# Five passes over a 4096 x 4096 adjacency: the products with two plain inputs moved into the loading of the strips, and narrower third and fourth passes

### What does this kernel compute?

```python
# x, h0, x2, y: (4096, 128); adj: (4096, 4096), 0/1 with ones on the diagonal
ln = lambda x: maximum(layernorm(x), 0)
# layer 0: softmax U over leaky_relu(f1_i + f2_j) where adj > 0
h = ln(x); U = softmax(where(adj > 0, leaky_relu(h @ a[:F] + (h @ a[F:]).T, 0.2), -9e15))
feat = soft_threshold(U @ h and terms of h)       # pass "a"
x = x + terms of (U @ feat), feat, h0             # pass "b"
# layer 1: a pruned adjacency; tanh(adj * adj), at most 350 entries of a row
h = ln(x); x = x + relu(new_adj @ (tanh(h @ W_proj + b_proj) @ W_gcn) + b_gcn)    # pass "1"
# layer 2: two small three-layer nets behind adj @ h and adj @ x2
h = ln(x); x = x + concat(net1(adj @ h), net2(adj @ x2)) @ Wm.T + bm              # pass "2"
# layer 3: softmax over leaky_relu(e1_i + e2_j), e2 from y; right side y
h = ln(x); att = softmax(where(adj > 0, leaky_relu(h @ a1 + (y @ a2).T), -9e15))
x = x + (0.5 * att * rowsum(adj) + 0.5 * adj) @ y                                 # pass "3"
```

### What does the change do?

- A new pass "x" runs while the strips load: the plain transposed strip times 512 columns of `RX` (`y` and `x2`, high and low parts), its sums combined by VectorE and stored to DRAM for later.
- Passes 1 and 2 keep 256 columns (the part that is computed). Their results are read from PSUM by VectorE itself; ScalarE evacuates nothing there.
- Pass a starts only when pass x has ended. Its masks are coded by VectorE during pass x (strips 0 to 11) and during pass a (strips 12 to 15).
- The right sides of passes 1 and 2 are made in SBUF, not stored and read back; half of that of pass b too. `R` becomes three parts (`RR`), and `GH` halves.
- Pass b has 256 columns a mask in place of 264. The first two strips of passes 1 and 2 run interleaved. The nets of the last strip are hooked into the first strip of pass 3, and of strips 0 and 1 VectorE codes all four chunks in pass 2.
- The prologue makes `RX` first and the other right sides on VectorE beside pass x; small loads move to the queues of ScalarE and GpSimd.

```diff
--- before.py
+++ after.py
...
+HW = 16 * RW
+LATE = 12
+LATE_PACE = [2, 2] + [1] * 12 + [0, 0]
+COMBINED = {2: (6,), 3: (7,), 4: (8,), 6: (9,), 7: (10,), 8: (11,), 10: (12,), 11: (13,)}
+EXPS_AT = (4, 4)
+F1_STRIP = 2
+HOOKS_B = (9, 11, 14)
+HOOKS_1 = (10, 14, 19)
+BANKS_A = ((2, 3), (4, 5))
+BANKS_B = ((6, 7), (0, 1))
+BANKS_1 = ((4, 5), (6, 7), (0, 1))
+BANKS_2 = ((2, 3), (0, 1))
+BANKS_3 = ((2, 3), (0, 1))
...
+        halves = RR[:].rearrange("p k n -> p (k n)")
+        RX = halves[:, 0:T * 512].rearrange("p (t c) -> p t c", c=512)
+        tiles = lambda k, n, c: RR[:, k, 0:n * c].rearrange("p (t c) -> p t c", c=c)
+        RA = tiles(0, 16, RW), tiles(2, 16, RW)
+        RB = tiles(0, 16, 512), tiles(1, 16, 512)
+        R1 = tiles(2, T, 256)
+        R2 = tiles(0, T, 256)
+        R3 = tiles(1, 16, RW), tiles(2, 16, RW)
...
-            def load_R(src, width, n, chunks, used=None):
-                dst = R[:, 0:T * width].rearrange("p (t c) -> p t c", c=width)
-                for c in chunks:
-                    if c == 3:
-                        sp.wait_ge(sm(used), 2 * S)
-                    else:
-                        sp.wait_ge(sm("R_free"), 3 * n + c + 1)
-                    ld(dst[:, 8 * c:8 * c + 8, :], src[:, 8 * c:8 * c + 8, :], f"R_in{c}")
...
+            def load_ra(c):
+                sp.wait_ge(sm("R_free"), c + 1)
+                if c == 0:
+                    sp.wait_ge(sm("ra_stored"), 16)
+                ld(RA[0][:, 8 * c:8 * c + 8, :], ra_d[:, 8 * c:8 * c + 8, :], f"R_in{c}")
+            store_ax(S - 3)
+            store_ax(S - 2)
+            load_ra(0)
+            load_ra(1)
...
+            for c in range(4):
+                t = slice(8 * c, 8 * c + 8)
+                v.do(ts(WKC[:, 2 * (c % 2)], PY[:, t, :], SM[:, 16:17], None, ALU.mult))
+                dve.wait_ge(sm("rx_high"), 2 * c + 1)
+                v.did(stt(RX[:, t, 256:384], RX[:, t, 0:128], -LO, WKC[:, 2 * (c % 2)], ALU.mult, ALU.add))
+                dve.wait_ge(sm("rx_high"), 2 * c + 2)
+                dve.wait_ge(sm("rx_wide"), c + 1)
+                stt(RX[:, t, 384:512], RX[:, t, 128:256], -LO, WKC[:, 2 * (c % 2) + 1], ALU.mult, ALU.add)\
+                    .then_inc(sm("rx_ready"), 1)
+            v.sync()
+            dve.wait_ge(sm("rx_ready"), 4)
...
+            def combine_x(s):
+                for it in range(2):
+                    dve.wait_ge(sm("ax_high"), 2 * s + it + 1)
+                    hi = EVx[:, s % 2, it * 256:(it + 1) * 256]
+                    stt(hi, ps[2 + 2 * (s % 2) + it][:, 256:512], 1.0 / LO, hi, ALU.mult, ALU.add).then_inc(sm("ax_ready"), 1)
...
+            def code(s, chunks):
+                late = s >= LATE
+                tmp = TMPS if late else TMP0
+                for ch in chunks:
+                    if ch == 0:
+                        n = 2 if 4 <= s < 12 else s % 2
+                        dve.wait_ge(sm(f"f1_in{n}"), 128 if n == 2 else 16 * (s // 2 + 1 if s < 4 else s // 2 - 3))
+                        if s == LATE:
+                            dve.wait_ge(sm("rows_used"), 16 * S)
+                        dve.wait_ge(sm("at_ready"), 8 * s + 8)
+                    done = 8 * s + 2 * ch
+                    if done >= 8:
+                        dve.wait_ge(sm("v_code"), done - 6)
+                    for jb in range(8 * ch, 8 * ch + 8):
+                        o = (jb - 8 * ch) * SW
+                        ins = compare(tmp[:, ch, o:o + SW], f1_home(s), 0, jb)
+                    ins.then_inc(sm("v_code"), 1)
+                    dve.wait_ge(sm("v_code"), done + 1)
+                    if ch == 0:
+                        dve.wait_ge(sm("prod_x"), 2 * s + 2)
+                    at = at_chunk(s, ch)
+                    tt(at, at, tmp[:, ch, :].bitcast(I32), ALU.bitwise_and).then_inc(sm("v_code"), 1)
+                    if ch == CH - 1:
+                        dve.engine_nop().then_inc(sm("compared"), 1)
+            def take(s, n, used):
+                if used:
+                    dve.wait_ge(sm(used[0]), used[1])
+                if n == 0:
+                    dve.wait_ge(sm("v_code"), 8 * max(s + 1, LATE))
+                ts(GHI[:, s % 2, :], AT[:, s * SB:(s + 1) * SB].bitcast(I32), POSITIVE[0], every(POSITIVE[1]),
+                   ALU.logical_shift_right, ALU.bitwise_and).then_inc(sm("taken"), 1)
...
+            for s in range(2, LATE):
+                for n in COMBINED.get(s, ()):
+                    combine_x(n)
+                code(s, range(CH))
+            combine_x(S - 2)
+            take(0, 0, None)
+            take(1, 0, None)
+            combine_x(S - 1)
...
+            late = [(s, ch) for s in range(LATE, S) for ch in range(CH)]
+            for s in range(S):
+                if s > 0:
+                    filter_1(s - 1)
+                    if s + 1 < S:
+                        take(s + 1, 0, ("prod_a", 2 * s))
+                    else:
+                        take(0, 1, ("prod_a", 2 * s))
+                    filter_2(s - 1)
+                for n in range(LATE_PACE[s]):
+                    k = sum(LATE_PACE[:s]) + n
+                    code(late[k][0], (late[k][1],))
...
+            def split_sums(dst, banks):
+                for k, b in enumerate(banks):
+                    v.did(dve.tensor_copy(dst[:, k, :], ps[b][:, 0:D]))
+                v.sync()
+                for k, b in enumerate(banks):
+                    ins = stt(dst[:, k, :], ps[b][:, D:2 * D], 1.0 / LO, dst[:, k, :], ALU.mult, ALU.add)
+                return ins
...
+            def prune(s):
+                x = ST32p[s % 2]
+                dve.wait_ge(sm("prod_1"), 2 * s + 2)
+                split_sums(T4[:, 0:2, :], BANKS_1[s % 3]).then_inc(sm("ev_free_1"), 1)
+                w1s.sync()
+                dve.wait_ge(sm("ev_free_1"), s + 1)
+                w1s.do(stt(WA[:], T4[:, 0:2, :], col(CG), two(BG), ALU.mult, ALU.add))
+                dve.wait_ge(sm(f"xin{s % 2}"), 8 * S + 16 * (s // 2 + 1))
+                if s >= 2:
+                    dve.wait_ge(sm(f"xb_stored{s % 2}"), 16 * (s // 2))
+                    dve.wait_ge(sm("hi_1"), s - 1)
+                stt(x[:], WA[:], 0.0, XIN[:, s % 2, :, :], ALU.max, ALU.add).then_inc(sm("xb_ready"), 1)
+                dve.wait_ge(sm("xb_ready"), s + 1)
+                normalise(w1s, x, s, "1")
+            def prune_2(s):
+                dve.wait_ge(sm("hi_1"), s + 1)
+                stt(R2[:, pair(s), 128:256], R2[:, pair(s), 0:128], -LO, T4[:, 2:4, :], ALU.mult, ALU.add)\
+                    .then_inc(sm("r2_ready"), 1)
...
+            for s in range(S):
+                if s == S - 1:
+                    take_3(0, range(CH), coded_2(0))
+                merge_0(s)
+                if s >= 1:
+                    normalise_2(s - 1, "2")
+                if s >= 2:
+                    code_2(s - 2, 0)
+                if s >= 1:
+                    merge_3(s - 1)
+                if s >= 2:
+                    for ch in range(1, in_2(s - 2)):
+                        code_2(s - 2, ch)
+                if s >= 1:
+                    attention_row(s - 1)
+                merge_1(s)
+                merge_2(s)
...
+            def keep(s, r):
+                if r == 0:
+                    if s == 6:
+                        act.wait_ge(sm("scores_made"), 1)
+                    elif s == 7:
+                        act.wait_ge(sm("ra_made"), 1)
+                        act.wait_ge(sm("h_stored"), 16)
+                    elif s == 9:
+                        act.wait_ge(sm("r3_made"), 1)
+                    elif s == 11:
+                        act.wait_ge(sm("r3_stored"), 16)
...
+            def high(c):
+                t = slice(8 * c, 8 * c + 8)
+                if c >= 2:
+                    act.wait_ge(sm("rx_ready"), c - 1)
+                A(RX[:, t, 0:128], PY[:, t, :], ACT.Copy, scale=col(SY)).then_inc(sm("rx_high"), 1)
+                A(RX[:, t, 128:256], PX2[:, t, :], ACT.Copy, scale=col(SX)).then_inc(sm("rx_high"), 1)
+                A(WKC[:, 2 * (c % 2) + 1], PX2[:, t, :], ACT.Copy, scale=col(SXL)).then_inc(sm("rx_wide"), 1)
...
+            def x_strip(s):
+                for u, (it, c8) in enumerate(crossed if s in (0, S - 1) else straight):
+                    if s + 1 < S and u % 2 == 0:
+                        transpose_pair(s + 1, u // 2)
+                    if s == F1_STRIP and u == 0:
+                        f1_transposed()
+                    if c8 == 0 and s >= 2:
+                        pe.wait_ge(sm("ax_ready"), 2 * (s - 2) + it + 1)
+                    if c8 % 2 == 0:
+                        pe.wait_ge(sm("at_ready"), s * 8 + c8 + it + 1)
+                        if s == 0:
+                            pe.wait_ge(sm("rx_ready"), c8 // 2 + 1)
+                    for jb in range(4 * c8, 4 * c8 + 4):
+                        ins = pe.matmul(ps[2 + 2 * (s % 2) + it][:], left(s, jb, it), RX[:, jb, :],
```

(149 more changed lines are left out.)

1245 lines of the change are left out of this document (544 added, 701 removed).

### Where does the old version spend its time?

One profiled execution on the slowest core, in us unless ns is written; L12 is line 12 of the kernel. 1 busy time (PEld: TensorE's weight loads), 2 busy tenths in 40 slices (PEclk: granted clock), 3 DMA queues, 4 the chain that ended last, 5 costly groups with the idle time before them and its releaser, 6 DMA issues.

```text
span 1544.1 us, 25023 instructions
## 1 busy us (share of the span) xinstructions
PE 1315.2 (85%) x9769; PEld 948.2 (61%) x9769; DVE 910.6 (59%) x2922; ACT 557.9 (36%) x897; POOL 48.5 (3%) x76
## 2 busy tenths in 40 slices
PE   0016099998998899999799999999999997999996
PEld 0005078787787788888444444355555555888885
DVE  5988488998987243333122222135665557978774
ACT  0054655565553577777521122122222221010100
POOL 3000000000000000000000000000000000000000
PEclk9998599999999999999899999999999996999998
DMA  7127787777774211111411011400000002111110
GB/s 219 44 77 180 162 268 241 246 247 235 242 243 157 67 42 46 38 49 39 141 56 38 31 42 41 136 15 14 15 18 14 14 21 120 48 33 42 37 33 26
DMA packets 125064, 145.89 MB, mean 94 GB/s; under 512 B 19296, under 2 KB 84880, under 8 KB 122768
## 3 DMA queue, kind: packets, MB, share of 16 engines
q1 hardware_dynamic: 100272, 135.74, 27.6%
q10 hardware_dynamic: 24672, 8.52, 2.8%
HBM read 112.47 MB, written 31.75 MB: 93 GB/s over the span
## 4 chain that ended last, share of the span: by engine, by line
issue 82%; PE 14%; DVE 2%; POOL 1%; POOLq 0%; DMA 0%; ACT 0%; DVEq 0%; SPq 0%
PE ps L1534 14%; DVE GH L701 1%; POOL AT L511 1%; DVE AT L549 0%; DVE AT L706 0%; POOL MV L519 0%; POOLq L521 0%; DMA F1R<-f 0%; DVE AT L552 0%; DVE GH L709 0%; POOL ST L499 0%; ACT WB L1447 0%; DVE T L769 0%; ACT EV L1307 0%; DVE ST L1054 0%
## 5 line engine op out<-in xcount | busy, mean ns | idle before, releaser
L1534 PE MATMUL ps<-R,GH 128*128 128x264 f16 x3072 | 706.7, 278 | 11.1 <-DMA R<-rb_s 6.4
L1534 PE MATMUL ps<-R,AT 128*128 128x264 f16 x3072 | 706.5, 278 | 0.0
L1593 PE MATMUL ps<-R,AT 128*128 128x512 f16 x2048 | 461.4, 381 | 8.4 <-DMA R<-r_s 5.0
L1593 PEld LDWEIGHTS ps<-R,AT 128*128 128x128 fp8e4 x2048 | 201.0, 98 | 240.1 <-DMA R<-r_s 6.0
L1534 PEld LDWEIGHTS ps<-R,GH 128*128 128x128 fp8e4 x3072 | 302.4, 98 | 58.0 <-issue 6.7
L1534 PEld LDWEIGHTS ps<-R,AT 128*128 128x128 fp8e4 x3072 | 302.4, 98 | 46.5
L701 DVE TENSOR_SCALAR GH<-F1R,F2N 128x256 uint8<-128x256 f32 x1024 | 283.7, 347 | 15.9 <-ACT AT L1295 12.8
L1307 ACT ACTIVATE EV<-ps 128x264 f32<-128x264 f32 (+1 forms) x256 | 100.5, 437 | 420.8 <-PE ps L1534 264.8
L1510 PE MATMUL ps<-IDB,STG 128*128 128x128 bf16 x1024 | 88.7, 226 | 169.9 <-ACT AT L1295 110.8
L1510 PEld LDWEIGHTS ps<-IDB,STG 128*128 128x128 bf16 x1024 | 68.8, 101 | 186.8 <-ACT AT L1295 113.1
L1295 ACT ACTIVATE AT<-ps 128x1024 uint8<-128x1024 bf16 x128 | 130.5, 1022 | 109.9 <-PE ps L1510 109.1
(11 more groups left out here) (193 smaller groups left out, 740.2 us busy)
## 6 DMA issues: line engine op xcount, KB each, us to landing
STG<-in_adj_dram SPq DMA_DIRECT2D x256, 256.0 KB, 3.6
r_s<-AT ACTq DMA_DIRECT2D x4, 2048.0 KB, 14.5
R<-r_s SPq DMA_DIRECT2D x8, 1024.0 KB, 5.0
rb_s<-ST SPq DMA_DIRECT2D x16, 264.0 KB, 3.4
R<-rb_s SPq DMA_DIRECT2D x4, 1056.0 KB, 5.0
R<-r_s SPq DMA_DIRECT2D x4, 1056.0 KB, 8.2
F1R<-f SPq DMA_DIRECT2D x32, 128.0 KB, 3.7
r_s<-ST SPq DMA_DIRECT2D x32, 128.0 KB, 1.8
```

The lines of the kernel that those rows point to most:

```text
L1534: ins = pe.matmul(ps[b][:, 0:RH], left, R3[:, jb, g * RH:(g + 1) * RH], start=jb == 0, stop=jb == T - 1, skip_group_check=True)
L1593: ins = pe.matmul(ps[2 * (1 - par) + it][:], ATf[:, s * SB + o:s * SB + o + D], R5[:, jb, :], start=jb == 0, stop=jb == T - 1)
```

### How long did it take before?

| | |
|---|---|
| profiled execution, span | 1545.96 us, 1544.1 us |
| TensorE busy, weight loads | 1315.2 us (85%), 948.2 us |
| VectorE busy, ScalarE busy, GpSimd busy | 910.6 us, 557.9 us, 48.5 us |
| matmuls of 264 columns (a, b, 3) | 6144 |
| matmuls of 512 columns (1, 2) | 2048 |
| stretch 0 to 113 us (prologue) | TensorE busy 6.57 us, VectorE 86.44 us |
| stretch 193 to 495 us (pass a from its second strip on) | TensorE 277.90 us, VectorE 266.57 us, DMA 239 GB/s |
| stretch 508 to 745 us (pass b) | TensorE 237.00 us, VectorE 87.24 us, ScalarE 172.22 us |
| stretch 757 to 983 us (pass 1) | TensorE 224.67 us, VectorE 52.42 us |
| stretch 990 to 1272 us (pass 2) | TensorE 278.35 us, VectorE 150.68 us |
| stretch 1303 to 1532 us (pass 3) | TensorE 226.08 us, VectorE 177.41 us |

### What was predicted before the run?

TensorE bounds the steady stretches, 92 to 100% busy; its waits can be won. Pass a starts at 365 us; passes a, b, 1 and 2 end at 595, 830, 950, 1152; pass 3 and tail give 1402 us, range 1365 to 1440.

### Did it help?

Run time went down by 7.2%.

| | before | after |
|---|---|---|
| median time, 4 runs each | 1547.17 us (1544.73 to 1552.20) | 1436.55 us (1435.02 to 1438.28) |
| ratio | | 0.9281 (95% interval 0.9254 to 0.9309) |
| span of the profiled execution | 1544.1 us | 1433.6 us |
| TensorE busy | 1315.2 us (85%) | 1308.9 us (91%) |
| VectorE, ScalarE, GpSimd busy | 910.6, 557.9, 48.5 us | 927.2, 488.8, 72.2 us |

The kernel is 110.6 us faster. TensorE is busy for almost the same time; what went is time in which it had nothing to do.

What follows compares the result with a forecast made beforehand.

Steps and rivals of the forecast that it cites:

- the pauses between passes: Between passes TensorE pauses for some 10, 10, 7 and 30 us before the change; counted as time that can be won.
- first matmul of pass a: After pass x: pass a starts near 365 us, where VectorE ends its prologue, coding of 12 strips and combines.
- pass a: Starting near 365 us, it takes 228 us at 180 matmuls in 20 us, to 595 us.
- pass b: After pass a: 233 us with its hooks, to 830 us.
- pass 1: After pass b, with 256 columns: 120 us, to 950 us.
- pass 2: TensorE needs 10.9 us a strip, VectorE 11 to 12 before waits; 12.7 a strip taken, about 200 us, to 1152.
- pass 3: After pass 2: 228 us and some 8 us of waiting for late masks.
- tail: The end of the kernel after pass 3: 12 us.
- the length of the loading: Pass x: loads of 4 MB and stores make each strip 18.5 to 19 us; TensorE alone through at 345 us.
- VectorE's coding: During pass x: 12 strips at 11.7 us each, beside some 150 us of prologue and the combines, ending near 365 us.
- The DMA's rate: In pass x: a strip's load of 4 MB moves at about 245 GB/s.
- The forecast's way to a slower kernel: Each strip's chain keeps passes 1 and 2 at 233 and 285 us, about 1600 us total; chance of slower 0.04.

### Why was the prediction right, and which of its terms were off?

**The main cause.** The kernel is 110.6 us faster because the products with the two plain inputs run under the loading of the strips, whose length they hardly set (pass x; the passes a, b, 1, 2 and 3 follow it). There, 768 of the 1024 matmuls, 164 us of TensorE's time, cost 21 us: that is all by which the kernel got faster when they were left out (1436.55 to 1415.55 us). Two runs in which pass x is the same, with a quarter of the products, differ by 6 us in its length, so the 21 us are no finer than that; they are far from 164. In passes 1 and 2 the same columns cost 180 us of 218 (1595.61 against 1415.55 us, the new order with 512 and with 256 columns), and in the old order 151 us of 212 (1547.25 to 1396.11 us). The prediction said this, in other words: columns are not saved, idle time of TensorE is.

**The steps from before to after,** from single runs of two kernels between them. The new order alone, with a quarter of the moved products left in the loading and passes 1 and 2 at 512 columns, is 48 us slower than before (1595.61 against 1547.25 us); the narrower passes then give 180 us; the other three quarters of the moved products take 21. Each step is a difference of neighbours, so that they add up to the whole -111 us proves nothing; their sizes are what counts. The 48 us hold what the shorter preparation of the right sides gave, which no run shows alone.

**The hand-overs between passes are no cause by themselves, but a part of it.** The forecast counted the pauses between passes, where right sides were stored and read back, as time to be won. With what else changed there they gave some 52 us: with 256 columns, passes 1 and 2 last 376.1 us in the old order and 324.1 us in the new one. That they need the narrow widths to be worth much is shown by the new order with 512 columns, where passes 1 and 2 last 512.3 us against 523.2.

**Direction and range.** 1402 us was forecast with 1365 to 1440; it was 1436.55, near the upper end. The 145 us of gain were too many by 35. Pass by pass, as spans of the profiled execution (its time is 1.8 us more); the terms of the forecast add up to 1400:

| term of the sum | forecast | measured |
|---|---|---|
| first matmul of pass a | 365 us | 382.3 us |
| pass a | 228 and 2 us | 230.5 us |
| pass b | 233 and 2 us | 240.6 us |
| pass 1 | 120 us | 116 us |
| pass 2 | 202 us | 208 us |
| pass 3 | 236 us | 243 us |
| tail | 12 us | 13 us |

Pass a ends where the first matmul of 256 columns starts, at 612.8 us, and pass b at the first matmul of pass 1, at 853.4 us; pass 1 ends where VectorE reads the sums of its last strip, at 969.9 us.

**The step that failed is the length of the loading.** The forecast let TensorE be through with the last strip of pass x at 345 us, at 18.5 to 19 us a strip, and took VectorE's coding as what ends last, at 365 us. Measured, it is the other way round: VectorE has coded its last strip of that stretch at 364.8 us, and the last product of pass x starts at 382.1 us, so pass a waits for TensorE and the loading. The strips take 335 us for 16, 20.9 us each. That VectorE's 365 us came true is luck. The forecast names some 150 us of prologue and 12 strips at 11.7 us; with 13 us of combines (32 at 0.42 us) that is 304 us. In the trace VectorE is busy for 267 of the first 365 us, and most of the rest it waits for ScalarE to read the sums of pass x (62.1 us).

The DMA's rate was as forecast, 245 GB/s against a measured 249. What the forecast had too small is the traffic beside the rows, as the view of the DMA for 47 to 382 us shows:

```profile
DMA packets 37962, 83.31 MB, mean 249 GB/s; under 512 B 4375, under 2 KB 4573, under 8 KB 37168
...
STG<-in_adj_dram SPq DMA_DIRECT2D x235, 256.0 KB, 3.4
```

Of the 83.3 MB moved in these 335 us, the 235 loads of rows are 61.6 MB and other transfers 21.7 MB. The forecast's 300 us for 16 strips at 245 GB/s hold 73.5 MB, which leaves 12 MB beside these rows, and not 22. But the length does not follow the bytes alone: with 27.5 MB of rows less (137.35 to 109.82 MB in the whole kernel), 110 us at that rate, it fell by 16 us only. So the mis-sized term is known, 18.5 to 19 us a strip for a measured 20.9, but how much of it is the bytes stays open.

Of TensorE's 45 idle us in the loading, 27 fall into two windows, 150 to 164 and 207 to 231 us, in which the DMA moves 369 and 348 GB/s for bulk stores and the rows come late. Spreading the second burst changed the time by 1.7 us only, so its place is not what costs. The Trainium skill, in "DMA: Bandwidth & Descriptors", section "Queues, rings and completion order", says that each DMA engine goes round between the queues that have work, a packet at a time. The trace agrees as far as it goes: the rows and the stores were issued on different queues, and while both had work the total rose by some 100 GB/s and the rows fell behind.

**What sets the loading is not one engine.** To the last product of pass x, leaving three quarters of the products out took 27 us off the 335 (32 in another kernel with the same pass x), 41% fewer row bytes took 16 us off, and both edits together 58 us. So each of the two edits alone leaves some of its gain behind the other limit. Why was only argued, not shown: four row buffers are in flight, each is freed when TensorE has transposed it, and the transposes stand in TensorE's order between the products, so the way to the next load holds a landing (3.5 us, median) and a wait for TensorE's turn in a row. No run changed the number of buffers.

**Pass b** was forecast at 233 us, and took 240.6. Its 2048 matmuls are faster as forecast, 109.2 ns with 256 columns in place of 112.6 ns with 264, and are 224 us of it; the rest is the three small products of the next layer, hooked in for each strip. Before, the pass took 257 us, so it did get shorter. It began at 488.5 us, and 96 of its matmuls ran ahead of a wait for the last part of the right side; the 237 us that the profile before shows from 508 to 745 us are not all of it:

```profile
488.49 0.29 PE L1534 MATMUL ps<-R,GH 128*128 128x264 f16 x1 [2.73 <-ACT EV L1307]
...
505.85 0.38 PE L1534 MATMUL ps<-R,GH 128*128 128x264 f16 x1 [6.39 <-DMA R<-rb_s]
```

**The forecast's way to a slower kernel did not come.** Passes 1 and 2 were to keep their old times if the chain of each strip through VectorE, GpSimd, ScalarE and the small nets held them. It did not in pass 1 (116 us, and TensorE 20 of 20 us busy), and in pass 2 it did a little: 12.3 us of waits for VectorE to read the sums.

### What carries over to other kernels?

Where a stage waits for its input to arrive, look for products that need nothing but the input and stand in a later stage that is bound by the engine: the same instructions can cost far less there (here 21 us for 164 us of matmuls). Count what else that stage then loses; here the pass that used to run under the loading had to move behind it, and without narrower passes the reordering alone is 48 us slower. And measure the two prices apart, by leaving the work out at the old place and at the new one; a sum of busy times tells neither.

### What did the runs show that I had not expected?

- To the last product of pass x, leaving out three quarters of the products and 41% of the row bytes give 27 and 16 us alone and 58 us together. To the first matmul of the next pass it is 22, 16 and 45 us, which looks like a plain sum; there 12.5 us of waiting for the right side of the next pass hide the rest.
- A burst of bulk transfers beside which TensorE is busy for only 8 of 24 us changed the time by 1.7 us when it was spread over the strips at the same bytes, within the spread of the runs.
- Leaving matmuls out lowered the clock of the work that was left: with a quarter of the products, TensorE was busy in the records for 185 of 313 us and was granted 0.75 of full clock on average; with all of them it was busy for 290 of 335 us and granted 0.95.
- From the chain that ended last in the kernel after (start us, length us, what):

```profile
871.84 110.93 PE ps L1639 x1016
...
1238.74 182.03 PE ps L1567 x1616
```

A stream of matmuls of 256 columns (passes 1 and 2) runs at 110.93 us / 1016 = 109.2 ns each, one of 264 columns (pass 3) at 182.03 us / 1616 = 112.6 ns. "TensorE: Matmul & The Clock Gate" of the Trainium skill, section "Back-to-back issue gap", has N / 2.4 + 2.5 ns for a matmul by itself, 109.2 and 112.5 ns, and the trace agrees though these are streams. The same section has about 131 ns for 512 columns in a stream. Here it is 215.8 ns, from the chain of the kernel with the new order and 512 columns in passes 1 and 2, and the measurement decides:

```profile
856.24 221.88 PE ps L1639 x1028
```
